# Rows of the expert blocks stored in order and gathered per image

## The diff under test

A block number is given out when an image's rows open a block of an expert, in the order of images, so `xs_dram` and `y_dram` have 71 x 512 rows and a block's place is fixed. The vector engine works out the numbers per image (`open_blocks`, `places`), the slots of all images are kept, and the index column goes. All 71 blocks are filled with zeros during images 0 and 1. A block's result is stored as it is; GpSimd gathers each image's two rows per token with 16 indirect DMAs, TensorE adds the pair while it turns them, and nine images are summed beside later blocks, seven after. The head streams x through nine buffers in place of four, splits the first keys on VectorE, takes 34 maxima ahead of image 0 in place of 40 and makes v and z earlier. There are four weight buffers in place of three, and one bank for the turned rows in place of two.

```diff
-STREAM = 4
+STREAM = 9
+AT_MAX0_FIRST = 33
+AT_VZ_FIRST = (24, 26, 28, 30)
+HEAD = 34
+def max_units(it, s):
+    def taken(n):
+        return HEAD + n + (n + 1) // 2
     if it < 0:
-        return s if s < LEAD else -1
-    return it * STEPS + s + LEAD
+        return range(s, s + 1) if s < HEAD else range(0)
+    first, last = it * STEPS + s + LEAD, it * STEPS + s + 1 + LEAD
+    if it == 0:
+        first, last = min(first, taken(s)), min(last, taken(s + 1))
+    return range(first, min(last, IMAGES * STEPS))
...
-        W_BUFS = 3
+        W_BUFS = 4
...
@@ sync
                 if it + 2 < IMAGES:
                     load_stacks(it + 2, 0)
+                if it in (0, 1):
+                    for b in range(it, BLOCKS, 2):
+                        sp.dma_start(xs_dram[b * SLOTS:(b + 1) * SLOTS, :].rearrange("(p j) c -> p (j c)", j=SUB),
+                                     a["fill"].rearrange("(p j) c -> p (j c)", j=SUB)).then_inc(fill_done, 16)
...
                 if it + 1 < IMAGES:
                     load_shift(it + 1, 0)
...
             def load_rows(b):
-                row = sp.value_load(table_i[0:1, 1, b:b + 1], min_val=0, max_val=XS_ROWS - SLOTS)
                 if b >= XS_BUFS:
-                    sp.wait_ge(y_sent[(b - XS_BUFS) % YR_BUFS], ((b - XS_BUFS) // YR_BUFS + 1) * SUB * 16)
+                    sp.wait_ge(y_gated, b - XS_BUFS + 1)
...
+            def store_rows(b):
+                sp.wait_ge(y_gated, b + 1)
+                sp.dma_start(y_dram[b * SLOTS:(b + 1) * SLOTS, :].rearrange("(p j) c -> p j c", j=SUB),
+                             y_row[b % YR_BUFS]).then_inc(y_sent[b % YR_BUFS], 16)
...
@@ gpsimd
-            for b in range(BLOCKS):
-                pool.wait_ge(y_gated, b + 1)
-                for j in range(SUB):
-                    pool.indirect_dma_start(y_dram[:, :],
...
             for k in range(IMAGES):
+                for n in range(YR_BUFS):
+                    pool.wait_ge(y_sent[n], y_stores(BLOCKS_FOR[k], n))
+                if k >= C_BUFS:
+                    pool.wait_ge(sum_turned, HALVES * (k - C_BUFS + 1))
+                for t in range(TILES):
+                    for n in range(TOP):
+                        pool.indirect_dma_start(y_pair[k % C_BUFS][:, t, n, :], None, y_dram[0:BLOCKS_FOR[k] * SLOTS, :],
...
@@ tensor
+            def add_rows(k):
+                pe.wait_ge(pair_in[k % C_BUFS], (k // C_BUFS + 1) * PAIR_INC)
+                for c in range(HALVES):
+                    if HALVES * k + c:
+                        pe.wait_ge(result_done, HALVES * k + c)
+                    for t in range(4):
+                        for n in range(TOP):
+                            mm = pe.matmul(ps[:, C_BANK, t * P:(t + 1) * P], y_pair[k % C_BUFS][:, 4 * c + t, n, :], ident[:, :],
+                                           start=(n == 0), stop=(n == TOP - 1))
+                    mm.then_inc(sum_turned, 1)
...
@@ vector
+            def open_blocks(k):
+                dve.wait_ge(side_ready, side_at["dispatch", k, 0] + 1)
+                then(dve.tensor_copy(counted[:, :], ps[:, SIDE_BANK, 0:(TILES + 1) * EXPERTS]))
+                dve.sem_inc(side_free, 1)
+                then(dve.tensor_tensor(base[:, k + 1, :], base[:, k, :], counted[:, TILES * EXPERTS:(TILES + 1) * EXPERTS],
+                                       ALU.add))
+                then(dve.tensor_tensor(count_cmp[:, :, :],
...
+                then(dve.tensor_reduce(opened[:, k + 1, :], count_cmp[:, :, :], AX.X, ALU.add))
+                then(dve.tensor_tensor(new, opened[:, k + 1, :], opened[:, k, :], ALU.subtract))
+
             def places(k):
+                at = EXPERTS * k
+                then(dve.tensor_tensor_scan(first_no[:, at + 1:at + 1 + EXPERTS], ones[:, :].broadcast_to([P, EXPERTS]), new,
+                                            first_no[:, at:at + 1], ALU.mult, ALU.add))
...
+                then(dve.tensor_tensor(by_expert(score), by_expert(place[:, :]), each(limit), ALU.is_ge))
+                then(dve.tensor_tensor(by_expert(score), by_expert(score), each(by), ALU.mult))
+                then(dve.tensor_tensor(place[:, :], place[:, :], score, ALU.add))
                 dve.sem_inc(place_done, 1)
```

More of the change, by code:

```diff
@@ L54 @@
 SUB = SLOTS // P
[L55 to L58, removed]
 ROW = P + 4
-GATE_COL, INDEX_COL = P, P + 1
+GATE_COL = P
 BLOCKS = (ALL_TOK * TOP + EXPERTS * (SLOTS - 1)) // SLOTS
 MAX_BLOCKS = ALL_TOK // SLOTS
-Y_ROWS = ALL_TOK * TOP + (EXPERTS + SPARE) * SLOTS
+BLOCKS_FOR = [min(BLOCKS, ((k + 1) * TOK * TOP + EXPERTS * (SLOTS - 1)) // SLOTS) for k in range(IMAGES)]
 W_COLS = 4 * FF + 4
@@ L123, in side_order @@
         steps += [(s, "turn_o", it, a) for a, s in enumerate(AT_TURN_O)]
-        steps += [(s, "vz", it + 1, b) for b, s in enumerate(AT_VZ)]
+        steps += [(s, "vz", it + 1, b) for b, s in enumerate(AT_VZ if it >= 0 else AT_VZ_FIRST)]
         for _, kind, j, part in sorted(steps):
@@ L313, in build @@
         y_pair = [part(2 * TOK).rearrange("p (t k c) -> p t k c", k=TOP, c=P) for _ in range(C_BUFS)]
-        y_sum = [part(TOK) for _ in range(2)]
         result = [part(TOK) for _ in range(C_BUFS)]
         T2_BUFS = 12
-        t2_in = [big_part(TOK).bitcast(F32) for _ in range(6)] + [part(TOK) for _ in range(T2_BUFS - 6)]
+        t2_in = [big_part(TOK).bitcast(F32) for _ in range(5)] + [part(TOK) for _ in range(T2_BUFS - 5)]
         ps = ctx.enter_context(nc.psum_tensor("ps", [P, 8, BANK], F32))
         E_BANK, M_BANK, O_BANK, SIDE_BANK = 0, 2, 6, 7
-        T_BANK, F_BANK, S_BANK, Y_BANK = 0, 2, 6, 7
+        T_BANK, C_BANK, F_BANK, S_BANK, Y_BANK = 0, 1, 2, 6, 7
         side = ps[:, SIDE_BANK, :]
@@ L331, in build @@
         t2_dram = dram("t2_dram", (IMAGES, P, TOK))
-        xs_dram = dram("xs_dram", (XS_ROWS, ROW))
-        y_dram = dram("y_dram", (Y_ROWS, P))
+        xs_dram = dram("xs_dram", (BLOCKS * SLOTS, ROW))
+        y_dram = dram("y_dram", (BLOCKS * SLOTS, P))
         const_in = sem("const_in")
         late_in = sem("late_in")
-        q0_split = sem("q0_split")
         dct_in = sem("dct_in")
         x_in = [sem(f"x_in{n}") for n in range(X_BUFS)]
-        o_in = [sem(f"o_in{n}") for n in range(2)]
+        o_in = [sem(f"o_in{n}") for n in range(STREAM - 2)]
         memset_done = sem("memset_done")
@@ L432, in build, with y_stores @@
         SENT_INC = TILES * 16
-        X_LATER = list(range(X_BUFS, IMAGES)) + list(range(FIRST, X_BUFS))
-        stream_buf = [x_buf[2], x_buf[3], o_flat[:, 0:TOK], o_flat[:, TOK:2 * TOK]]
-        stream_in = [x_in[2], x_in[3], o_in[0], o_in[1]]
+        PAIR_INC = TOP * TILES * 16
+        def y_stores(blocks, n):
+            return 16 * ((blocks + YR_BUFS - 1 - n) // YR_BUFS)
+        SUM_FROM, SUM_EVERY = 19, 6
+        sum_at = {SUM_FROM + SUM_EVERY * k: k for k in range(IMAGES) if SUM_FROM + SUM_EVERY * k < BLOCKS - 1}
+        SUMS_LATE = range(len(sum_at), IMAGES)
+        X_LATER = list(range(X_BUFS, IMAGES))
+        X_LATER[STREAM:STREAM] = list(range(FIRST, X_BUFS))
+        stream_buf = [x_buf[2], x_buf[3], o_flat[:, 0:TOK], o_flat[:, TOK:2 * TOK], probs_flat[:, 2 * TOK:3 * TOK],
+                      probs_flat[:, 3 * TOK:4 * TOK], z[0], z[1], forward]
+        stream_in = [x_in[2], x_in[3]] + o_in
         def x_loads(k):
@@ L522, in _ @@
                     load_shift(it + 1, 0)
[L524 to L529, removed]
             for k in range(TOP):
                 sp.wait_ge(sent[k], IMAGES * SENT_INC)
-            sp.wait_ge(score_ready, 2 * IMAGES * STEPS)
             sp.wait_ge(value_done, IMAGES * UNITS)
@@ L547, in load_weights @@
                              w_dram[bass.ds(e, 1), :, :].rearrange("e p c -> p (e c)")).then_inc(w_in[b % W_BUFS], 16)
-            for b in range(BLOCKS + XS_AHEAD):
+            def store_rows(b):
+                sp.wait_ge(y_gated, b + 1)
+                sp.dma_start(y_dram[b * SLOTS:(b + 1) * SLOTS, :].rearrange("(p j) c -> p j c", j=SUB),
+                             y_row[b % YR_BUFS]).then_inc(y_sent[b % YR_BUFS], 16)
+            for b in range(BLOCKS + Y_BEHIND):
                 if b < BLOCKS:
                     load_rows(b)
-                if 0 <= b - XS_AHEAD:
+                if 0 <= b - XS_AHEAD < BLOCKS:
                     load_weights(b - XS_AHEAD)
+                if 0 <= b - Y_BEHIND:
+                    store_rows(b - Y_BEHIND)
                 if T2_FROM <= b < T2_FROM + T2_BUFS:
@@ L556, in _ @@
                     sp.dma_start(t2_in[b - T2_FROM], t2_dram[b - T2_FROM]).then_inc(t2_in_done, 16)
[L558 to L568, removed]
+            for k in range(T2_BUFS, IMAGES):
+                sp.wait_ge(result_done, HALVES * (k - T2_BUFS + 1))
+                sp.dma_start(t2_in[k - T2_BUFS], t2_dram[k]).then_inc(t2_late, 16)
         @block.gpsimd
@@ L594, in _ @@
             pool.memset(fade[:, :], FADE)
+            pool.memset(ones[:, :], 1.0)
+            pool.memset(base[:, 0, :], 0.0)
```

(121 more changed lines are left out.)

125 lines of the change are left out of this document (54 added, 71 removed).

## What the kernel has to compute

```python
x = x + conv_gate(group_norm(x)) # scale of each channel and image, from DCT projections
t = tokens(x) # 16 x 1024 tokens x 128
t = t + attention(layer_norm(t)) # 8 heads of 16, softmax part and a decay part exp(-|i-j|/e)
n = layer_norm(t)
top_vals, top_idx = top_k(n @ wg + bg, 2) # 8 experts, two per token
gate_w = softmax(top_vals)
y[e] = relu(n @ w1[e] + b1[e]) @ w2[e] + b2[e] # 128 -> 256 -> 128
t = t + sum over the two chosen experts of gate_w * y[e]
```

## Baseline

| stretch, us | what runs | PE busy | DVE busy | POOL busy | PE clock |
|---|---|---|---|---|---|
| 0 to 150 | head, first maxima | 64.3 | 107.9 | 55.5 | 0.59 to 1.00 |
| 250 to 1950 | attention loop | 1635.1 | 1390.4 | 670.6 | 0.99 |
| 2030 to 2090 | last image's rows sent, table | 5.2 | 21.5 | 34.6 | 0.50 |
| 2120 to 2420 | blocks | 210.1 | 166.3 | 181.0 | 0.86 to 0.93 |
| 2540 to 2634 | sums by image | 32.1 | 19.5 | 46.9 | 0.50 |

### Its profile

How to read it: one execution, slowest core, us unless ns; L and a number is a source line. 1 busy time by engine, 2 the same in 40 slices (tenths; PEclk the granted TensorE clock), 3 DMA queues, 4 the chain that set the end, 5 groups by cost and what they waited for, 6 DMA issues and landing times.

```text
span 2634.2 us, 33117 instructions
## 1 busy us (share of the span) xinstructions
PE 2222.4 (84%) x11552; PEld 909.5 (35%) x11552; DVE 1880.2 (71%) x2551; ACT 1455.1 (55%) x2833; POOL 1122.8 (43%) x1244
## 2 busy tenths in 40 slices
PE   2499999999999999999999999998986277767744
PEld 1123332323333332333333232332322255545533
DVE  7777888878887888888788888887741455555522
ACT  1047766766676676767677677666664033333320
POOL 5203316244442615344261625433233465656654
PEclk9879999999999999999999999999997598898865
DMA  4422223131313223131223313121111376555549
GB/s 134 141 68 73 70 68 112 51 105 33 97 47 96 77 65 105 31 99 38 93 65 89 105 25 105 33 89 42 45 72 36 107 234 203 168 165 178 167 144 344
DMA packets 109926, 264.83 MB, mean 101 GB/s; under 512 B 23048, under 2 KB 40912, under 8 KB 103184
## 3 DMA queue, kind: packets, MB, share of 16 engines
q1 hardware_dynamic: 87600, 217.77, 26.8%
q0 software_dynamic: 17280, 35.95, 3.9%
q10 hardware_dynamic: 4880, 8.99, 0.9%
HBM read 154.63 MB, written 111.56 MB: 101 GB/s over the span
## 4 chain that ended last, share of the span: by engine, by line
PE 56%; ACT 12%; another core or an unknown queue 7%; POOL 7%; issue 7%; DVE 6%; DMA 3%; SPq 1%; POOLq 0%; ACTq 0%; DVEq 0%
PE ps L847 16%; PE ps L835 15%; PE ps L815 12%; ACT region L1104 8%; DVE row_max L1348 3%; PE ps L792 2%; DMA region<-y_dram 2%; ACT region L1183 1%; POOL norm_v L612 1%; POOL region L616 1%; PE ps L800 1%; PE ps L804 1%; POOL region L615 1%; PE ps L879 1%
## 5 line engine op out<-in xcount | busy, mean ns | idle before, releaser
L1348 DVE TENSOR_REDUCE row_max<-ps 128x1 f32<-128x1024 f32 x1024 | 1238.7, 1219 | 315.4 <-PE ps L815 258.1
L1104 ACT ACTIVATE region<-ps 128x512 f32<-128x512 f32 x2048 | 1112.7, 595 | 543.6 <-PE ps L835 470.0
L835 PE MATMUL ps<-big 99*128 99x512 bf16 x2048 | 670.9, 388 | 56.7 <-ACT region L1104 24.9
L815 PE MATMUL ps<-big 96*128 96x512 bf16 x2048 | 625.5, 387 | 43.5 <-DMA big<-k_rows 33.0
L847 PE MATMUL ps<-region 128*32 128x512 f32 x4096 | 553.0, 612 | 0.7 <-ACT region L1104 0.7
L835 PEld LDWEIGHTS ps<-big 99*128 99x128 bf16 x2048 | 161.4, 98 | 716.5 <-ACT region L1104 610.6
L722 POOL DMA_INDIRECT y_dram<-region x284 | 272.0, 958 | 195.7 <-ACT region L1183 113.6
L815 PEld LDWEIGHTS ps<-big 96*128 96x128 bf16 x2048 | 200.4, 99 | 264.5 <-issue 41.1
L663 POOL DMA_INDIRECT xs_dram<-region,slot x256 | 255.7, 999 | 81.3 <-issue 71.9
L604 POOL TENSOR_TENSOR norm_v<-norm 128x8 f32<-128x8 f32 x32 | 6.7, 210 | 659.2 <-DVE norm L1339 659.1
L968 PE MATMUL ps<-big 128*128 128x512 f32 x284 | 135.8, 478 | 105.4 <-DMA big<-w_dram 54.0
(11 more groups left out here) (191 smaller groups left out, 2212.0 us busy)
## 6 DMA issues: line engine op xcount, KB each, us to landing
big<-w_dram SPq DMA_DIRECT2D x71, 514.0 KB
big<-q_rows SPq DMA_DIRECT2D x32, 768.0 KB, 5.6
big<-k_rows SPq DMA_DIRECT2D x32, 768.0 KB, 8.0
region<-xs_dram SPq DMA_DIRECT2D x71, 264.0 KB
region<-y_dram SPq DMA_DIRECT2D x16, 1024.0 KB, 10.5
region<-in_x SPq DMA_DIRECT2D x28, 512.0 KB, 6.0
q_rows<-q_parts SPq DMA_DIRECT2D x16, 768.0 KB
k_rows<-k_parts SPq DMA_DIRECT2D x16, 768.0 KB
```

The lines of the kernel that those rows point to most:

```text
L815: mm = pe.matmul(ps[:, M_BANK + 2 * (n % 2) + c, :], q_stack[k % 2][0:SHIFT_ROW, h, t * P:(t + 1) * P], k_stack[k % 2][0:SHIFT_ROW, h, c * ...
L835: pe.matmul(ps[:, E_BANK + i, :], k_stack[k % 2][:, h, t * P:(t + 1) * P], q_stack[k % 2][:, h, c * BANK:(c + 1) * BANK], start=True, stop ...
L1104: act.activation(probs[:, u % 2, 2 * p + i, :], ps[:, E_BANK + i, :], ACT.Exp, scale=DH ** -0.5).then_inc(exp_done, 1)
L1348: dve.tensor_reduce(row_max[:, n:n + 1], ps[:, at:at + 2, :], AX.XY, ALU.max).then_inc(max_done, 1)
```

## A guess before measuring

Three stretches bound the kernel: a head with TensorE nearly idle, an attention loop about 96% busy, and 71 expert blocks with sums. 2632 - 15 + 30 + 15 - 85 - 3 = 2574 us, range 2525 to 2622.

## Measured

Run time went up by 4.3%.

The changed kernel takes 2749.61 us (median of nine, 2736.72 to 2756.74) against 2635.06 us for the kernel before in the same comparison (ten runs): a ratio of 1.043 (95% interval 1.0409 to 1.0451), so 4.3% slower. Its profiled execution took 2739.77 us, span 2738.0, against a span of 2634.2 before.

A forecast was written before the change was run, and what follows sets the result against it.

The forecast's parts named there:

- The blocks: 71 expert blocks: plain stores and a fourth weight buffer remove waits, about 5.1 us per block against 6.27: -85 us.
- The end: Behind the blocks: four images of 16 gathers take 80 us, the end stays near the 97 us of before: 0.
- The fills: First images: 36 zero fills need about 32 us ahead of image 1's shift load, delaying its scores: +30 us.
- The head: Before image 0: nine x buffers let the queries' store go earlier, six fewer lead units save 1.2 us each: -15 us.
- The block numbering: Each image's end: some 14 small vector operations, about 3.5 us per image, most absorbed: +15 us.
- The junction ahead of the blocks: Between the attention loop and the blocks: the junction is emptier than before: -3 us.

## Afterwards

### Why the prediction was wrong

The prediction was 2574 us, faster; the kernel came out at 2749.61 us, 4.3% slower. The step that failed is the largest term, the blocks: the gathers beside them were given no cost on TensorE. The blocks account for 123 of the 166 us between the forecast and the profiled execution (2739.77 us).

**The blocks, forecast at -85 us, measured +38 us.** The step read: the scalar engine's waits for the scattered stores and the tensor engine's waits for weights go away, so a block takes about 5.1 us in place of 6.27. The waits for weights did go (62.2 us in the blocks before, 7.3 after), and without any gather beside it the changed chain is faster than forecast. The main cause of the loss is that GpSimd's gathers run beside the blocks in uninterrupted runs of 16 (20 us), and that in such a run TensorE's results reach the other engines late: ScalarE waits up to 18.5 us for one. With all gathers and sums moved behind the blocks, the 71 blocks took 283 us (3.99 us each, TensorE 95% busy at a granted clock of 0.99); with the gathers beside them they took 487.6 us; with the gathers beside them but the nine sums left out still 456.7 us; with the same gathers in fours that are waited for 384.6 us. So against the 449.4 us of the kernel before the changed chain wins 166 us, the gathers take back about 174, and the nine sums, which the prediction named without a price of their own, 31 to 39 (these differences are across chips, whose like stages differed by up to 4%). The prediction had taken the indirect DMAs for a matter of GpSimd's own time, four at 1.26 us a block, and had asked only whether that time fits beside the blocks.

The trace of the kernel before already had the sign, and it was read as something else. There the scatters came in runs of 4 to 12. Of the 14 runs of 12 that lie in the blocks, 13 were followed by the end of a wait of ScalarE of over 4 us, about 2.2 us behind the run's end; these waits are marked "remote" (nothing recorded ended near the moment that released them). None of the 15 runs of 4 or 8 was followed so, though three such waits ended inside a run of 8 or with it. Rows of ScalarE, GpSimd and TensorE of that timeline:

```profile
2320.14 0.60 ACT L1169 ACTIVATE big<-ps 128x512 fp32r<-128x512 f32 x1 [0.89 <-remote]
2329.35 0.69 ACT L1175 ACTIVATE region<-ps,big 128x512 f32<-128x512 f32 x1 [8.61 <-remote]
...
2326.16 0.95 POOL L722 DMA_INDIRECT y_dram<-region  x1 [0.30 <-issue]
...
2320.79 0.40 PE L970 MATMUL ps<-big 128*128 128x512 f32 x1
...
2330.09 0.53 PE L968 MATMUL ps<-big 128*128 128x512 f32 x1 [3.73 <-ACT region L1175]
...
2330.84 0.63 PE L970 MATMUL ps<-big 128*128 128x512 f32 x1
```

The line that waits 8.61 us, L1175, is the one that takes the second layer's result from TensorE; the wait for a scattered store stands in another line, L1183. The second layer's matmuls are recorded as done at 2321.2. So the 121.9 us that the prediction put down to the scattered stores were waits for TensorE's results beside a run of indirect DMAs. Replacing the scatters by plain stores took that run away, and the gathers brought longer ones back. The attention loop of the kernel before had the sign too, in small: GpSimd scatters there in runs of 8, and all 22 waits marked "remote" of ScalarE and VectorE in 1,700 us of it (none longer than 3.9 us) end 8.5 to 11.6 us behind the start of such a run.

The same step also took TensorE's 4.5 us per block for its work. That was at a mean granted clock of 0.87: behind the wait shown above, in which TensorE too stood idle for 3.73 us, its matmuls took 0.63 us in place of 0.40. Without gathers the same work took 3.8 us a block (269.17 us over 71).

**The end, forecast at 0, measured +24 us.** Four images of gathers at 20 us were counted, 80 us, and GpSimd did issue 64 there (the stretch took 92.4 us in the kernel before, where the forecast had 97). But the sums there had late completions as well: two half sums, recorded as 3.7 us of matmuls each, were seen by VectorE 25 and 29 us after they had begun, and GpSimd, which needs a finished sum to reuse a buffer, stood idle for 12.8 us:

```profile
2632.11 0.69 DVE L1635 TENSOR_TENSOR region<-region,ps 128x512 f32<-128x512 f32 x1 [2.28 <-PE ps L1025]
2635.53 0.69 DVE L1635 TENSOR_TENSOR region<-region,ps 128x512 f32<-128x512 f32 x1 [2.73 <-PE ps L1025]
2642.04 0.69 DVE L1635 TENSOR_TENSOR region<-region,ps 128x512 f32<-128x512 f32 x1 [5.82 <-remote]
2667.89 0.69 DVE L1635 TENSOR_TENSOR region<-region,ps 128x512 f32<-128x512 f32 x1 [25.16 <-remote]
2697.41 0.69 DVE L1635 TENSOR_TENSOR region<-big,ps 128x512 f32<-128x512 f32 x1 [28.84 <-remote]
...
2642.78 3.66 PE L1025 MATMUL ps<-ident,region 128*128 128x128 f32 x16 [4.39 <-DVE region L1635]
2668.72 3.76 PE L1025 MATMUL ps<-ident,region 128*128 128x128 f32 x16 [22.28 <-issue]
...
2702.31 0.94 POOL L744 DMA_INDIRECT region<-y_dram,slot  x1 [12.79 <-PE ps L1025]
```

A run of 48 gathers goes from 2629.9 to 2689.5 here, and nothing else is left to do but these sums; VectorE waits longer for each than for the one before. With every gather issued in fours no sum was late, but some 100 gathers were left for the end, and it took 178 us.

**The fills, forecast at +30 us, measured +51 us.** The mechanism was right for image 0, forecast at +30 us and measured at +32.4: 36 fills of 264 KB stand ahead of the next image's shift load in the same queue, and TensorE waited 27.68 us for it. With the fills spread over all images behind each shift load, images 0 and 1 took 120.0 and 115.9 us in place of about 148 and 138 on the same chip, so about 49 us of the two images were the fills. The step spoke of 71 fills ahead of image 1's shift load, but 36 stand there, and only these were priced: the term was too small because only image 0 was charged. In image 1 the other 35 fills stand ahead of a load of x, ScalarE waited 15.12 us for that load and TensorE 15.02 us for ScalarE, and the image lost 18.7 us. The Trainium skill (DMA: Bandwidth & Descriptors, section on queues, rings and completion order) says that on each DMA engine descriptors are taken in the ring's order. The trace agrees: the first scores of image 1 came 16.7 us behind the issue of the shift load, against 7.2 us in the kernel before, where no fills stood ahead of it. The rest of the delay is the sync engine's, which needed 23.88 us to issue the 36 fills.

**The head, forecast at -15 us, measured -19.9 us**, as argued: the queries' store went out at 54.8 in place of 68.2, and fewer maxima stand ahead of image 0. The forecast's two items, 13.4 us for the store and 7.2 for six maxima, sum to 20.6 and not to 15.

**The block numbering, forecast at +15 us, measured +7.6 us** over 14 images, half a microsecond each, against 3.5 us of new VectorE work forecast per image; where the rest went was not traced. The junction ahead of the blocks took 3.2 us more in place of 3 less.

With the fills spread and the gathers beside the blocks in fours, the kernel took 1.0096 times the kernel before, against 1.043 for the change. The two causes thus explain most of the loss. What is left lies behind the blocks: in that run the blocks took 388 us and what follows 163 us (92.4 in the kernel before), because the slower gathers end later and the last 48, in one run, made sums late again.

What holds TensorE's results up in a long run of indirect DMAs is not settled. Shown is that taking the gathers away, or breaking their runs, takes the late results away, and that plain DMAs do not bring them: in the blocks without gathers these moved 287 GB/s. Whether it is the pause in GpSimd's issuing or that nothing is in flight was not told apart: waiting for every four gathers to land does both.

### What to carry to other kernels

Before moving indirect DMAs beside a TensorE stage, look in the trace for waits marked "remote" that end at or just behind the end of a run of GpSimd's indirect DMAs; if there are any, the price is paid in TensorE's results, not in GpSimd's time alone, and it grows with the length of the run. Break such runs up, or give them a stage that does not need TensorE, and check whether their total still fits ahead of the end. A bulk transfer put on a queue belongs behind every small load that the next stage starts with, and it is charged to each image in which it lies, not to the first alone.

### What the runs showed of the hardware

- In runs of back-to-back indirect DMAs at a pitch of 1.25 us TensorE's results come late, and the more so the longer the run has lasted: behind the start of the run at 2629.9 the half sums' semaphores came 0.0, 0.6, 3.6, 21.4 and 24.8 us behind the recorded end of their matmuls, and again 0.0, 0.6, 3.5 and 6.4 us behind that at 2702.3. GpSimd's pitch and VectorE's own operations (0.69 us) stayed as they were.
- The longest wait of ScalarE or VectorE marked "remote" was 1.4 us beside runs of 4 (blocks, gathers in fours), 3.9 beside runs of 8 (attention loop of the kernel before), 10.0 where runs went up to 12 (its blocks), 18.5 beside runs of 16 (blocks of the change) and 28.8 beside a run of 48 (its end).
- The Trainium skill (SBUF — State Buffer, section "Who interferes with whom") says that a DMA never contends with a compute engine. The plain DMAs of these runs agree with that: at 287 GB/s TensorE was 95% busy. The runs do not show where the hold-up beside indirect DMAs lies, at SBUF or elsewhere, but the blocks at 283 us without and 457 us with gathers beside them say that a stage's time can depend on them.
- The recorded start and end of a matmul do not tell when its result was there: a half sum recorded as done at 2298.57 was signalled at 2308.46, so the consumer's start has to be read.
- The mean granted clock of the blocks was 0.99 without gathers, 0.92 with fours and 0.86 with runs of 16. The lower means are a mix of two levels, 2.4 and 1.2 GHz: behind an idle stretch of 10.53 us that ended at 2312.76, matmuls took 0.63 us (the lower level) in place of 0.40.
